# Denominator products over 32-column runs, and the expert loads issued by ScalarE during attention, in a decoder layer on eight cores

## The chip, the cores and the metric

The kernel runs on all 8 cores of one Trainium2 chip, two dies of four cores each. The metric is the device time in microseconds of the slowest core. Each core computes the output of its own 128 tokens and shares nothing with the others while it runs.

## The reference, cut to what matters

One decoder layer over 2 sequences of 512 tokens of width 128, in fp32. A self-attention with 16 heads of width 64 over 4 key heads comes first, then a cross-attention to 32 context tokens, then a block with a small self-attention (16 heads of width 8) and a mixture of 8 experts in which each token takes the one expert with the highest gate value.

```python
x = x + attn(_layernorm(x), Wq, Wk, Wv, Wo)       # 16 heads, rotary, a slope per head on the distance
x = x + xattn(_layernorm(x), ctx, W_q, W_k, W_v, W_o, b_o)
x = x + ffn(_layernorm(x), ...)                   # msa, then one of 8 experts per token
...
attn = softmax(q @ k.T / sqrt(64) + slopes * rel)
out  = (attn @ v).transpose(0, 2, 1, 3).reshape(b, l, 1024) @ Wo
...
h = gelu(einsum('td,edh->teh', xf, w1)); y = einsum('teh,ehd->ted', h, w2)
out = einsum('te,ted->td', one_hot(argmax(xf @ gate_w + gate_b)), y)
```

## The kernel before

**Stages.** Each core computes all 512 tokens of its sequence in the first two blocks, then its own 128 in the last. On the time axis of the profile: loads, first normalisation and first projections to about 24 us; the 16 heads of the first attention (v = 0 to 15) from there to about 131 us; its last pair and residual to 145; cross-attention to 162; the small self-attention to 188; normalisation, gate and experts to 213.

**The plan.** The first attention is a hand-written list, `PLAN`, that `attention_plan()` (line 84) builds. Each engine walks through the same list and takes the entries that are its own, in order; semaphores join the lists. The entries are: `sq` a tile of 128 queries by 512 keys, of which VectorE takes the maximum; `m` the row of maxima for a head; `st` a transposed tile of scores, of which ScalarE takes the exponential; `sum` the addition of a head's four exponential tiles, on GpSimd (into `psums`); `pv` the products with the values; `den` the denominators; `pvout` and `denout` ScalarE's copies of both results from the PSUM; `wo` the output projection; `rc` and `res` VectorE's reciprocal and its addition to the residual. `proj`, `swap`, `cos`, `sin`, `add`, `hi`, `lo` make the queries and keys of later heads, which are split into a high and a low part.

**The order around a denominator.** Heads come in pairs, p = 0 to 7. For p = 0 to 5 the products `den` (lines 601 to 604) follow `pv` and stand ahead of `st` (2p+3, 2); `denout` (1235) and `pvout` (1229) stand ahead of `st` (2p+3, 3). TensorE, ScalarE and VectorE are in order. `psums` holds, for each of a pair's two heads, 128 partitions by 512 columns, and query `t * 128 + q` of the head is column `t * 128 + q`. For each of four tiles of 32 output partitions, TensorE multiplies a block of ones with 32 values of q, all four t and both heads, 256 columns in the order q, j, t with t fastest. A transfer of SyncE (434) then turns the four rows into a column per query (`dcols`), which `rc` reads (952). The last two pairs go another way (597, 587), which the change doesn't touch.

**SyncE's list.** SyncE issues all transfers. In `PLAN` order it moves the high and low parts of queries into the operands (`high_operands`, 409, and `low_operands`, 417), the row of maxima of each head into `qaux` (`maximum_row`, 396, needed by `st` (n, 0)), the position rows (391), the denominators (434), and from head 6 on a small load per head (440). Behind the list stand the large loads of the last block: the two halves of `w1` into `warena` (445), `w2` into `w2s` (448) and `w_msa` into `prepw` (450). `warena` and `w2s` hold other things before: the projection weights until these are split (`a_whi`, `a_wlo`), and the position rows (`a_qaux`). `prepw` is free when the cross-attention's keys are prepared (`p_done`).

**Who waits for the loads.** `s_later` (160) counts the small loads and `w_msa`: GpSimd waits for it ahead of the mask conversion (1352), TensorE ahead of the small self-attention (756). ScalarE waits for `e_w2` behind its attention list (1241) and then splits w2 (1243). TensorE waits for `e_w1` ahead of the experts (811).

Of the kernel before, what the change touches and what calls it, by code (L numbers as in the profile page):

```python
# [17 lines left out]
P = 128  # L18
B, L, D = 2, 512, 128
QT = L // P  # L20
# [8 lines left out]
E, HID = 8, 512  # L29
# [49 lines left out]
LATE = 2  # L79
ROWS_PE = 1  # L80
LATER_AT = 6


def attention_plan():
# [103 lines left out]
def decoder_kernel(nc, x, mask, first_w, rest_w, cos_sin, w_v, wo_att, aux_q, aux_k, prep_w, prep_ctx, bo_x, ln_cols, w_msa, w_mv, w_proj, split_cols, gate_w, gate_b, expert_id, w1, w2, out):  # L188
    ctx = ExitStack()
    with ctx:  # L190
# [18 lines left out]
        ones = sb("ones", [P, HD])  # L209
# [6 lines left out]
        w1s = warena[:].rearrange("p (e h) -> p e h", e=E)  # L216
        w2s = sb("w2s", [P, HT, E * D])
# [13 lines left out]
        psums = sb("psums", [P, 4, L])  # L231
# [5 lines left out]
        dsb = sb("dsb", [P, L])  # L237
# [17 lines left out]
        wm = prepw[:].rearrange("p a h d -> p (a h d)").rearrange("p (g n c) -> p g n c", g=MG, n=2)  # L255
# [31 lines left out]
        def den_bank(p):  # L287
            return MISC[turn(("den", p))[0]] if p < PAIRS - 2 else ROWB
# [4 lines left out]
        s_later, s_wv, s_wo = sem("s_later"), sem("s_wv"), sem("s_wo")  # L293
# [4 lines left out]
        a_whi, a_wlo = sem("a_whi"), sem("a_wlo")  # L298
# [6 lines left out]
        a_qaux = [sem(f"a_qaux{s}") for s in range(2)]  # L305
# [4 lines left out]
        a_out, a_outs, a_den, a_dens = sem("a_out"), sem("a_outs"), sem("a_den"), sem("a_dens")  # L310
        a_rc, a_norm, a_last, a_lastres = sem("a_rc"), sem("a_norm"), sem("a_last"), sem("a_lastres")
        p_blk, p_done = sem("p_blk"), sem("p_done")
# [12 lines left out]
        e_w1, e_w2, e_w2hi, e_w2lo = (sem(f"e_{n}") for n in ("w1", "w2", "w2hi", "w2lo"))  # L325
# [45 lines left out]
        def _(sp):  # L371
# [51 lines left out]
            for e in PLAN:  # L423
# [14 lines left out]
                elif e[0] == "st" and e[2] == 1 and LATER_AT <= e[1] < LATER_AT + len(later):  # L438
                    dst, src = later[e[1] - LATER_AT]
                    sp.dma_start(dst[:], src).then_inc(s_later, 16)  # L440
            sp.wait_ge(a_whi, 2)
            sp.wait_ge(a_wlo, 2)
            for c in range(2):
                half = slice(c * E // 2, (c + 1) * E // 2)
                sp.dma_start(w1s[:, half], w1.rearrange("e d h -> d e h")[:, half]).then_inc(e_w1, 16)
            sp.wait_ge(a_qaux[0], 32)
            sp.wait_ge(a_qaux[1], 32)
            sp.dma_start(w2s[:], w2).then_inc(e_w2, 16)
            sp.wait_ge(p_done, 2)
            sp.dma_start(wm, w_msa).then_inc(s_later, 16)  # L450

            sp.wait_ge(e_acc, 1)
            sp.dma_start(out, acc[:, 0]).then_inc(s_out, 16)
# [4 lines left out]
        def _(pe):  # L458
# [35 lines left out]
            def attention(e):  # L494
# [3 lines left out]
                elif kind == "proj":  # L498
# [4 lines left out]
                    mb, done = (early_bank(i, turned), a_first) if i in EARLY else (take(e), a_misc[turn(e)[0]])  # L503
                    cols = slice(weight_block(i, turned) * P, (weight_block(i, turned) + 1) * P)

                    for w, xT in ((wlo, xhi), (whi, xhi), (whi, xlo)):
                        if xT is xlo:
                            pe.wait_ge(s_xlo, 1)
                        ins = nc.tensor.matmul(mb[:], w[:, cols], xT[:], start=(w is wlo), stop=(xT is xlo))  # L509
# [67 lines left out]
                elif kind == "den":  # L577
# [4 lines left out]
                    else:  # L582
# [15 lines left out]
                                                           ones[:, 0:1], start=not last or (t, j) == (0, 0), stop=not last)  # L598
                        ins.then_inc(a_den, 1)
                        return  # L600
                    sums = psums[:, 2 * (p % 2):2 * (p % 2) + 2].rearrange("k j (t q) -> k q j t", t=QT)
                    for n in range(4):
                        ins = nc.tensor.matmul(mb[32 * n:32 * n + 32, 0:2 * P], ones[:, 0:32], sums[:, 32 * n:32 * n + 32], start=True, stop=True)
                    ins.then_inc(done, 1)
                elif kind == "wo":
                    p = e[1]
# [538 lines left out]
        def _(act):  # L1145
# [20 lines left out]
            def attention(e):  # L1166
# [38 lines left out]
                elif kind == "hi1":  # L1205
                    i, kp = e[1], JOBS[e[1]][1]
                    act.wait_ge(a_qk, i + 1)
                    nc.scalar.copy(klohi[HD:P, 2 * kp + 1], qk[HD:P, i % 2])
                    nc.scalar.copy(khaux[0:HD, 2 * kp + 1], qk[HD:P, i % 2]).then_inc(a_khigh, 1)
                elif kind == "vout":  # L1210
                    b, before = turn(("v", e[1]))
                    act.wait_ge(a_misc[b], before + 1)
                    nc.scalar.copy(vst[:, 2 * e[1]:2 * e[1] + 2].rearrange("p t g d -> p (t g d)"), MISC[b][:]).then_inc(a_mfree[b], 1)
                elif kind == "m" and e[1] < ROWS_PE:
                    n = e[1]
                    act.wait_ge(a_m, n + 1)
                    nc.scalar.copy(qaux[MROW:MROW + 1, n % SLOTS].rearrange("o (q t) -> o t q", t=QT),
                                   ROWB[0:1, :].rearrange("o (t q) -> o t q", t=QT)).then_inc(a_mrow, 1)
                elif kind == "st":
                    n, t = e[1:]  # L1220
                    act.wait_ge(a_st, QT * n + t + 1)
                    if t == 0 and n >= 4:
                        act.wait_ge(a_psum, n - 3)
                    nc.scalar.activation(probs[:, n % 4, t], STB[t % 2][:], ACT.Exp, scale=HD ** -0.5).then_inc(a_exp, 1)  # L1224
                elif kind == "pvout":
                    p = e[1]
                    act.wait_ge(a_out, p + 1)
                    for cols in ((slice(0, L),) if p < PAIRS - 1 else (slice(0, L // 2), slice(L // 2, L))):
                        nc.scalar.copy(otsb[:, p % 2, cols], OUTB[:, cols]).then_inc(a_outs, 1)  # L1229
                elif kind == "denout":  # L1230
                    p = e[1]
                    act.wait_ge(a_misc[turn(("den", p))[0]], turn(("den", p))[1] + 1)
                    if p >= 1:
                        act.wait_ge(a_rc, p)
                    nc.scalar.copy(dsb[:, 0:2 * P], den_bank(p)[:, 0:2 * P]).then_inc(a_dens, 1)

            for e in PLAN:
                attention(e)


            act.wait_ge(e_w2, 16)
# [232 lines left out]
```

## Time and profile before

| | us |
|---|---|
| Median of 3 runs | 215.72 |
| Lowest, highest | 215.68, 216.27 |
| The profiled execution | 215.59 |
| Its span, core 1 (the slowest) | 213.7 |
| Spans of cores 0 to 7 | 211.5, 213.7, 210.8, 212.5, 211.8, 213.1, 212.3, 213.1 |
| Busy on core 1: TensorE, VectorE, ScalarE, GpSimd | 196.8, 131.2, 107.2, 102.3 |

The profile is of one execution. TensorE is called PE there, its weight load PEld, VectorE DVE, ScalarE ACT, GpSimd POOL, and SPq is SyncE's queue, whose rows are issues of transfers. An fp32 product is shown as two records. The granted clock is given as a share of full speed. Where a row counts several instructions (x2), they are merged, and its duration is that of all with their gaps.

### The profile page before, as it was taken

What the parts mean: (1) busy time and instruction counts of PE and PEld (TensorE: products, weight loads), DVE (VectorE), ACT (ScalarE), POOL (GpSimd) and SP (SyncE); (2) the same over time, 40 slices, a digit from 0 to 9 for tenths busy, and PEclk for the clock granted to TensorE, in tenths of its full rate; (3) what the DMA queues carried; (4) which work ended last, traced back from release to release, by engine and by line L of the source; (5) the groups of instructions that cost most, each with busy time, mean ns of one, the idle gap of its engine ahead of it and who ended that gap; (6) DMA issues with size and microseconds to landing.
All of it is one profiled execution on the core that took longest, in us unless ns stands there. A gap on an engine that the chain in (4) does not pass through costs nothing. (4 is left out here: it accounts for less than half of the span.)

```text
span 213.7 us, 3608 instructions; the slowest of 8 cores (210.8 to 213.7 us)
## 1 busy us (share of the span) xinstructions
PE 196.8 (92%) x1333; PEld 128.5 (60%) x1333; DVE 131.2 (61%) x293; ACT 107.2 (50%) x194; POOL 102.3 (48%) x85
## 2 busy tenths in 40 slices
PE   8589889999999999999999999997998899987994
PEld 8457667645547546465463656475885544466994
DVE  1489858985887929669375510347967887126324
ACT  2368878776966476555352633072223376750020
POOL 7242656497549747867585654046212890001000
PEclk9979999999999999999999996799999999999999
DMA  5973264660006521605300089900000000000000
GB/s 112 255 187 74 58 141 101 151 148 0 7 0 153 122 38 13 146 2 111 61 2 3 5 203 345 311 29 0 3 0 3 0 0 2 3 0 3 0 3 12
DMA packets 11142, 15.01 MB, mean 70 GB/s; under 512 B 4883, under 2 KB 6035, under 8 KB 10964
## 3 DMA queue, kind: packets, MB, share of 16 engines
q1 hardware_dynamic: 11124, 14.78, 28.2%
q8 instruction: 11, 0.18, 0.4%
q14 instruction: 7, 0.06, 0.1%
HBM read 8.36 MB, written 0.07 MB: 39 GB/s over the span
## 5 line engine op out<-in xcount | busy, mean ns | idle before, releaser
L943 DVE TENSOR_REDUCE mneg<-bank 128x1 fp32r<-128x512 f32 x64 | 42.8, 686 | 25.0 <-PE bank L534 24.2
L1224 ACT ACTIVATE probs<-bank 128x512 f32<-128x512 f32 x64 | 37.0, 603 | 34.3 <-PE bank L566 33.4
L1341 POOL TENSOR_TENSOR psums<-psums,probs 128x512 f32<-128x512 f32 x31 | 42.5, 1370 | 14.3 <-ACT probs L1224 12.6
L573 PE MATMUL bank<-probs,vst 128*64 128x512 f32 x128 | 32.6, 633 | 0.0
L534 PE MATMUL bank<-khaux,qaux 96*128 96x512 f32 x64 | 29.1, 462 | 2.4 <-DMA qaux<-qhi 1.0
L565 PE MATMUL bank<-qaux,khaux 97*128 97x512 f32 x64 | 28.9, 452 | 0.6 <-ACT probs L1224 0.6
L643 PE MATMUL bank<-onesb 128*128 128x128 bf16 x360 | 26.7, 234 | 1.5 <-DVE onesb L851 1.1
L1341 POOL TENSOR_TENSOR psums<-probs 128x512 f32<-128x512 f32 x16 | 20.5, 1284 | 11.9 <-ACT probs L1224 11.9
L643 PEld LDWEIGHTS bank<-onesb 128*128 128x128 bf16 x360 | 23.9, 106 | 3.5 <-DVE onesb L851 1.1
L566 PE MATMUL bank<-qfull,klohi 128*128 128x512 f32 x64 | 25.7, 402 | 0.0
L534 PEld LDWEIGHTS bank<-khaux,qaux 96*128 96x128 f32 x64 | 19.6, 309 | 9.8 <-DVE mneg L943 5.3
L565 PEld LDWEIGHTS bank<-qaux,khaux 97*128 97x128 f32 x64 | 12.2, 190 | 15.8 <-issue 12.0
L1187 ACT COPY rope_s<-bank 32x512 f32<-32x512 f32 x32 | 18.7, 584 | 3.4 <-PE bank L509 2.9
L573 PEld LDWEIGHTS bank<-probs,vst 128*64 128x64 f32 x128 | 8.1, 142 | 14.4 <-issue 10.5
L1331 POOL TENSOR_TENSOR qlo<-qk,qhi 128x512 fp32r<-128x512 f32 x7 | 9.0, 1285 | 10.5 <-ACT qhi L1203 10.5
L966 DVE SCALAR_TENSOR_TENSOR xres<-bank,rlast,xres 128x128 f32<-128x128 f32 x48 | 13.0, 344 | 0.5
L566 PEld LDWEIGHTS bank<-qfull,klohi 128*128 128x128 f32 x64 | 12.3, 192 | 1.2
L1069 DVE TENSOR_REDUCE mmax<-bank 128x1 fp32r<-128x512 f32 x16 | 10.9, 690 | 3.2 <-PE bank L726 3.1
L1289 ACT ACTIVATE probs<-bank 128x512 f32<-128x512 f32 x16 | 9.5, 595 | 3.3 <-PE bank L743 3.2
L934 DVE TENSOR_TENSOR qk<-rope_c,rope_s 128x512 f32<-128x512 f32 x10 | 10.5, 1050 | 0.1
L1229 ACT COPY otsb<-bank 128x512 f32<-128x512 f32 (+1 forms) x9 | 4.7, 535 | 10.0 <-PE bank L573 10.0
L726 PE MATMUL bank<-qfull 128*128 128x512 f32 x16 | 8.2, 520 | 1.2 <-DVE mmax L1069 1.2
(194 smaller groups left out, 292.1 us busy)
## 6 DMA issues: line engine op xcount, KB each, us to landing
qfull<-qhi SPq DMA_DIRECT2D x16, 128.0 KB, 2.4
qfull<-qlo SPq DMA_DIRECT2D x16, 128.0 KB, 2.4
warena<-in_w SPq DMA_DIRECT2D x2, 1024.0 KB, 9.4
w2s<-in_w SPq DMA_DIRECT2D x1, 2048.0 KB, 17.6
qaux<-qhi SPq DMA_DIRECT2D x15, 128.0 KB, 2.3
cossin<-in_cos_sin SPq DMA_DIRECT2D x1, 512.0 KB, 7.0
warena<-in_rest_w SPq DMA_DIRECT2D x1, 512.0 KB, 8.8
prepw<-in_prep_w SPq DMA_DIRECT2D x1, 512.0 KB, 10.3
```

What stands on the lines that cost most here:

```text
L534: nc.tensor.matmul(MAXB[t % 2][:], qaux[0:MROW, u].rearrange("k (q t) -> k t q", t=QT)[:, t], khaux[0:MROW, g], start=True, stop=True).the ...
L565: nc.tensor.matmul(STB[t % 2][:], khaux[0:MROW + 1, g, keys], qaux[0:MROW + 1, u], start=True, stop=False)
L566: nc.tensor.matmul(STB[t % 2][:], klohi[:, g, keys], qfull[:, u], start=False, stop=True).then_inc(a_st, 1)
L573: ins = nc.tensor.matmul(OUTB[HD * j:HD * j + HD, :], vst[:, t, p // 2], probs[:, (2 * p + j) % 4, t], start=(t == 0), stop=(t == QT - 1))
L643: nc.tensor.matmul(idle[:, 0:P], onesb[:], onesb[:], start=True, stop=True)
L934: nc.vector.tensor_tensor(qk[:, i % 2], rope_c[:, i % 2], rope_s[:, i % 2], ALU.add).then_inc(a_qk, 1)
L943: nc.vector.tensor_reduce(mneg[:, n % 2, t:t + 1], MAXB[t % 2][:], AX.X, ALU.max, negate=True).then_inc(a_mx, 1)
L966: ins = nc.vector.scalar_tensor_tensor(out=xres[:, t], in0=mb[j][:, t * P:(t + 1) * P], scalar=rlast[:, k, j, t:t + 1], in1=xres[:, t], op ...
L1069: nc.vector.tensor_reduce(mmax[:, n:n + 1], MAXB[n % 2][:], AX.X, ALU.max, negate=True).then_inc(m_mx, 1)
L1187: ins = nc.scalar.copy(rope_s[dst, i % 2], mb[src, :])
L1224: nc.scalar.activation(probs[:, n % 4, t], STB[t % 2][:], ACT.Exp, scale=HD ** -0.5).then_inc(a_exp, 1)
L1341: ins = nc.gpsimd.tensor_tensor(sums, probs[:, n % 4, 0] if t == 1 else sums, probs[:, n % 4, t], ALU.add)
```

## The change

It has two parts. In `den` the 256 columns that a product reads are ordered j, t, q with q fastest, so that they come in eight runs of 32 adjacent columns; ScalarE's copy of the result then writes into `dsb` in the order that it had before (q, then j and t), and the transfer behind it is the same. The four large loads are taken from the end of SyncE's list and issued by ScalarE, each behind the third exponential (t = 2) of a head: the halves of `w1` in heads 5 and 6, `w_msa` in head 8, `w2` in head 10, with the waits that SyncE had (ahead of `w1` only `a_wlo`; ScalarE itself counts `a_whi`).

```diff
--- before.py
+++ after.py
@@ -79,6 +79,7 @@
 LATE = 2
 ROWS_PE = 1
 LATER_AT = 6
+WEIGHTS_AT = (5, 6, 8, 10)
 
 
 def attention_plan():
@@ -438,16 +439,6 @@
                 elif e[0] == "st" and e[2] == 1 and LATER_AT <= e[1] < LATER_AT + len(later):
                     dst, src = later[e[1] - LATER_AT]
                     sp.dma_start(dst[:], src).then_inc(s_later, 16)
-            sp.wait_ge(a_whi, 2)
-            sp.wait_ge(a_wlo, 2)
-            for c in range(2):
-                half = slice(c * E // 2, (c + 1) * E // 2)
-                sp.dma_start(w1s[:, half], w1.rearrange("e d h -> d e h")[:, half]).then_inc(e_w1, 16)
-            sp.wait_ge(a_qaux[0], 32)
-            sp.wait_ge(a_qaux[1], 32)
-            sp.dma_start(w2s[:], w2).then_inc(e_w2, 16)
-            sp.wait_ge(p_done, 2)
-            sp.dma_start(wm, w_msa).then_inc(s_later, 16)
 
             sp.wait_ge(e_acc, 1)
             sp.dma_start(out, acc[:, 0]).then_inc(s_out, 16)
@@ -598,9 +589,9 @@
                                                            ones[:, 0:1], start=not last or (t, j) == (0, 0), stop=not last)
                         ins.then_inc(a_den, 1)
                         return
-                    sums = psums[:, 2 * (p % 2):2 * (p % 2) + 2].rearrange("k j (t q) -> k q j t", t=QT)
+                    sums = psums[:, 2 * (p % 2):2 * (p % 2) + 2].rearrange("k j (t q) -> k (j t) q", t=QT)
                     for n in range(4):
-                        ins = nc.tensor.matmul(mb[32 * n:32 * n + 32, 0:2 * P], ones[:, 0:32], sums[:, 32 * n:32 * n + 32], start=True, stop=True)
+                        ins = nc.tensor.matmul(mb[32 * n:32 * n + 32, 0:2 * P], ones[:, 0:32], sums[:, :, 32 * n:32 * n + 32], start=True, stop=True)
                     ins.then_inc(done, 1)
                 elif kind == "wo":
                     p = e[1]
@@ -1232,10 +1223,27 @@
                     act.wait_ge(a_misc[turn(("den", p))[0]], turn(("den", p))[1] + 1)
                     if p >= 1:
                         act.wait_ge(a_rc, p)
-                    nc.scalar.copy(dsb[:, 0:2 * P], den_bank(p)[:, 0:2 * P]).then_inc(a_dens, 1)
+                    nc.scalar.copy(dsb[:, 0:2 * P].rearrange("k (m n) -> k n m", m=32),
+                                   den_bank(p)[:, 0:2 * P].rearrange("k (n m) -> k n m", m=32)).then_inc(a_dens, 1)
+
+            def expert_weights(n):
+                if n == 0:
+                    act.wait_ge(a_wlo, 2)
+                if n < 2:
+                    half = slice(n * E // 2, (n + 1) * E // 2)
+                    act.dma_start(w1s[:, half], w1.rearrange("e d h -> d e h")[:, half]).then_inc(e_w1, 16)
+                elif n == 2:
+                    act.wait_ge(p_done, 2)
+                    act.dma_start(wm, w_msa).then_inc(s_later, 16)
+                else:
+                    for s in range(2):
+                        act.wait_ge(a_qaux[s], 32)
+                    act.dma_start(w2s[:], w2).then_inc(e_w2, 16)
 
             for e in PLAN:
                 attention(e)
+                if e[0] == "st" and e[2] == 2 and e[1] in WEIGHTS_AT:
+                    expert_weights(WEIGHTS_AT.index(e[1]))
 
 
             act.wait_ge(e_w2, 16)
```

## Rows read from the trace of the kernel before

**Rows 1.** Stage of core 1: us, busy PE PEld DVE ACT POOL, clock, DMA, GB/s

```profile
60.00:121.00 61.00, 60.65 (x309) 33.48 (x308) 41.09 (x86) 33.57 (x63) 41.17 (x32) 1.00 0.28 57
```

**Rows 2.** Waits of TensorE and ScalarE, 45 to 131 us: total, times, longest

```profile
PE bank L565 <- ACT probs L1224: 0.6, 2, 0.4
PE bank L534 <- DVE mneg L943: 0.2, 1, 0.2
ACT probs L1224 <- PE bank L566: 32.6, 19, 3.5
```

**Rows 3.** Timeline of core 1: start, us, engine, line, operation [idle before, releaser]

```profile
88.88 1.94 PE L573 MATMUL bank<-probs,vst 128*64 128x512 f32 x8
90.74 1.25 PE L603 MATMUL bank<-psums,ones 128*32 128x256 f32 x8
91.93 0.19 PEld L565 LDWEIGHTS bank<-qaux,khaux 97*128 97x128 f32 x1 [1.03 <-issue]
...
174.56 0.43 PE L751 MATMUL bank<-probs,psums 128*32 128x128 f32 x8
174.91 0.19 PEld L726 LDWEIGHTS bank<-qfull 128*128 128x128 f32 x1 [0.20 <-issue]
```

**Rows 4.** Timeline of core 1 behind pair 0's product

```profile
50.71 0.60 ACT L1224 ACTIVATE probs<-bank 128x512 f32<-128x512 f32 x1 [1.67 <-PE bank L566]
...
56.18 0.50 PE L565 MATMUL bank<-qaux,khaux 97*128 97x512 f32 x1 [0.39 <-ACT probs L1224]
```

**Rows 5.** Groups of ScalarE by line, shapes apart: count, busy us, mean ns, idle before

```profile
L1235 ACT COPY dsb<-bank 128x256 f32<-128x256 f32 x6 | 2.4, 393 | 0.0
L1286 ACT CAST qfull<-bank 1x512 fp32r<-1x512 f32 x4 | 2.3, 575 | 4.3 <-PE bank L733 4.2
L1217 ACT CAST qaux<-bank 1x512 fp32r<-1x512 f32 x1 | 1.1, 1062 | 0.0
```

**Rows 6.** Timeline of core 1 around pair 1's product (63.48)

```profile
63.53 1.14 SPq L409 DMA_DIRECT2D qaux<-qhi  x2
65.44 0.60 ACT L1224 ACTIVATE probs<-bank 128x512 f32<-128x512 f32 x1 [0.70 <-PE bank L566]
66.65 0.31 PEld L534 LDWEIGHTS bank<-khaux,qaux 96*128 96x128 f32 x1 [0.20 <-issue]
67.21 0.59 SPq L434 DMA_DIRECT2D dcols<-dsb  x1
70.97 0.18 DVE L952 RECIPROCAL rlast<-dcols 128x8 f32<-128x8 f32 x1
```

**Rows 7.** Transfers: issues, KB, median us to landing; last row: row of maxima, least/median/most

```profile
qaux<-qhi SPq DMA_DIRECT2D x15, 128.0 KB, 2.3
prepw<-in_w_msa SPq DMA_DIRECT2D x1, 512.0 KB, 18.2
DMA to landing us min/median/max: 1.9/2.1/3.7
```

**Rows 8.** Timeline of core 1: issues of SyncE, and head 12's first score tile

```profile
101.52 0.58 SPq L396 DMA_DIRECT2D qaux<-mneg  x1
106.46 0.47 PE L565 MATMUL bank<-qaux,khaux 97*128 97x512 f32 x1
...
121.47 0.93 SPq L445 DMA_DIRECT2D warena<-in_w  x2
122.99 1.54 SPq L450 DMA_DIRECT2D prepw<-in_w_msa  x1
```

**Rows 9.** Timeline of core 1 in the tail

```profile
140.99 3.90 ACT L1243 CAST qaux<-w2s 128x1024 fp32r<-128x1024 f32 x4
145.38 0.72 POOL L1361 TENSOR_TENSOR rstd<-vareps,minus_half 128x2 f32<-128x2 f32 x1 [1.75 <-DVE vareps L999]
```

**Rows 10.** Stage 130 to 136 us on core 1, then on core 2

```profile
130.00:136.00 6.00, 6.00 (x26) 3.20 (x28) 2.16 (x8) 0.94 (x2) 2.48 (x2) 0.50 1.08 339
130.00:136.00 6.00, 6.00 (x37) 3.27 (x35) 2.16 (x8) 0.00 (x0) 1.10 (x1) 0.78 0.96 291
```

## The prediction

> **What bounds the kernel now.** The view by stages comes first [rows 1]: from 60 to 121 us TensorE is busy 60.65 of 61 us at the full granted clock, VectorE and GpSimd 41 each, ScalarE 34. The waits come next [rows 2]: in the 86 us from 45 to 131 TensorE waited 0.8 us in all for others, while ScalarE waited 32.6 us for TensorE's score tiles, in 19 waits of 1.7 us in the mean. So in heads 3 to 13 a microsecond taken off TensorE's own list is a microsecond off the span, unless something that doesn't move with it is late next. The third view is the timeline around one denominator product (pair 3), beside products that also use 32-wide column tiles [rows 3]. Last come the transfers [rows 6 to 8], and what the next stage waits for [rows 9].
>
> The profiled execution took 215.59 us (span 213.7 on core 1, so 1.9 outside it); the median of the runs is 215.72. The two stand 0.13 apart and I work against 215.59.
>
> **The products.** Six pairs (0 to 5) have four fp32 products of 256 columns each, one to each 32-column tile of the array, two records each. In [rows 3] those of pair 3 start at 90.74 and the next weights load at 91.93: they hold TensorE for 1.19 us. The later attention output (L751) also has four fp32 products on four 32-wide tiles, but of 128 adjacent columns: 174.56 to 174.91, so 0.35 us. For 256 columns I add what 128 columns more cost in the 512-column products ahead of pair 3: 88.88 to 90.74 is 1.86 us for two steps, 0.93 a step, 0.23 for each 128 columns. Estimate for the new form: 0.35 + 0.23 = 0.58 us, a saving of 0.61 a pair. That four tiles run beside one another at this rate is what L751 shows; what the old form has beyond it is that neighbouring columns lie 512 bytes apart. The new form reads runs of 32 adjacent columns, which no product of this trace does. Its bounds: 0.58 (the trace has nothing that streams faster) and 1.19 (no gain); more than that I exclude, since no two neighbouring columns come to lie further apart than now. I take 0.58, because 31 of 32 steps are like those of L751.
>
> The Trainium skill (Advanced Engine Details and Errata, SBUF Cachelines) says that reads keep full performance while consecutive accesses hit one 16-byte line, of which at least two hits are needed. By it runs of 32 fp32 values go at full rate and the sum stays the one above, and the form of now pays at each column; the trace agrees as far as 1.19 us stand against an estimate of 0.58.
>
> **Where the saving passes.** The product of pair p stands ahead of the third score tile of head 2p+3, and ScalarE's and VectorE's work behind it starts from that tile, so the tail mostly moves along. Two pairs are different.
>
> Pair 0: from 50.71 ScalarE works without a gap (exponentials, two copies, two key copies, a swap) up to the exponential for which TensorE waits 0.39 us before 56.18 [rows 4]. The chain begins with the tile behind the product, so 0.61 earlier, but the denominator copy is in it. That copy (L1235) takes 0.393 us [rows 5]. In the new order it writes with a step of 8 elements. The nearest row is L1217, a copy of 512 elements that writes with a step of 4: 1.062 us, against 0.575 for one of the same size into adjacent elements (L1286) [rows 5]; 0.487 / 512 = 0.95 ns an element, 0.24 us for 256. Bounds 0.39 (no cost) and 0.88 (twice that surplus); I take 0.63. Pair 0 gives 0.61 - 0.24 = 0.37. For pairs 1 to 5 the 0.24 goes into ScalarE's waits [rows 2].
>
> Pair 1: SyncE issues the two moves of the next heads' high parts from 63.53 on, 0.57 apart, and they land 2.3 us after issue [rows 6, 7], so at 66.4. The maximum tile that needs them (head 8) loads its weights at 66.65, after an idle 0.20 of the loading port [rows 6]; a maximum tile with nothing to wait for shows none. The moves hang on a copy that ScalarE ended before the product began, so they come no sooner. Of pair 1's 0.61 I count nothing; bounds 0 and 0.61.
>
> Pairs 2 to 5: 4 x 0.61 = 2.44.
>
> **The loads.** Taken away: four issues at the end of SyncE's list, on which nothing is due afterwards but the output; nothing gained. What waited for the loads in the tail was GpSimd's mask conversion, until 141.2; it then still stood idle 1.75 us before it took up VectorE's variance at 145.38. ScalarE's split of w2 began at 140.99 right behind its last output copy, with no wait [rows 9]. So earlier landing gives nothing there either; late there are the residual sums and the statistics.
>
> Added: four issues on ScalarE behind the third exponential of heads 5, 6, 8 and 10; their waits (weights split, prepared keys, position rows) are met long before. SyncE's issues of the w1 halves take 0.47 us each, its longest, with three loads queued ahead, 1.54 [rows 8]; at the other end stands nothing, if the issue runs while the exponential does. Behind it in heads 6, 8 and 10 is only the fourth exponential; in head 5 also the output copy, the denominator copy and head 6's first exponential. ScalarE's mean wait of 1.7 us a head [rows 2] takes up 0.47 and the copy's 0.24; with 1.54 up to 0.1 would be left over. I take 0.
>
> New is the traffic: 4.5 MB that ran when no operand was on its way now share the transfer engines with the moves of attention. They took from 121.47 to 122.99 + 18.2 = 141.2, 19.7 us [rows 7, 8], 0.23 MB a us, so each half of w1 runs 4.4 us and w2s 8.8. A row of maxima takes 2.1 us to land, and at worst 3.7, the one issued next behind the load of wos [rows 7]. A small move beside a load thus costs between nothing and the rest of the load. Most have room: the row of head 12, issued at 101.52, would land at 103.6 and is asked for at 106.46 [rows 8]. I take 0, and keep the other ends for the rivals.
>
> **Sum.** 0.37 + 0 + 2.44 = 2.8 us; 215.59 - 2.8 = **212.8 us**.
>
> **The rivals.**
> *Moves slowed by loads: 214.6 us.* If a small move beside a load takes 1.6 us more (3.7 against 2.1), the high parts for head 8 land at 68.0: the first w1 load is issued behind the exponential of 65.44, while they are on their way. That is 1.6 us of TensorE's path. Pair 1's denominator columns (issued 67.21, so there at 69.3, used at 70.97 [rows 6]) have 1.4 us left after the longer copy: 0.2 more, as VectorE's reciprocal stands ahead of its maxima. 2.8 - 1.8 = 1.0 left. For it: these moves never ran beside 1 MB. Against: most of their own time is over by then.
>
> The Trainium skill (DMA: Bandwidth & Descriptors, Issuing engines are not separate DMA queues) says that transfers issued by either engine run on the same 16 engines and interleave; by that rule a queue of its own shields nothing, and this rival's mechanism is at work. What it makes of the time is the 214.6 above.
>
> *Moves held behind a whole load, slower: 217.6 us.* If a small move waits for every byte issued before it, w2s (issued near 98.2, 8.8 us and some 2 to land) holds head 12's row of maxima until 109.0, where it would be asked for at 105.9: 3.1 us. The first half of w1 (66 + 4.4 + 2 = 72.4) holds pair 1's columns past their use at 71.0: 1.5 more. 4.6 lost against 2.8 gained is 1.8 slower. It decides from the point where the row of head 12 takes over 4.3 us to land. Against it: the move behind wos lost 1.6 us, not the load's own whole time.
>
> *The change doesn't do what it says: 215.8 us.* If the four tiles or a jump after 32 columns set the 1.19 us, nothing is gained and the longer copy costs pair 0's 0.24.
>
> *Another half-clock stretch: 211.5 us.* In 130 to 136 us core 1 has a granted clock of 0.50 (1.2 GHz, the lower level) throughout, core 2 of 0.78 [rows 10], each behind a run of one-column products. All starts move by up to 2.8 us, so where the stretch falls can move too. Core 1 would gain 6 x (0.78 - 0.50) = 1.7 us of full-clock work with core 2's, but other cores are then the slowest; I allow 1.3 either way.
>
> **How the numbers follow.** Forecast 0.58, slowed moves 0.18, held moves 0.08, no gain 0.08, shorter half-clock stretch 0.08. A measurement of this kernel can't tell less than 0.3% (0.65 us) from no change. Faster: 0.58 + 0.08 + 0.15 of the slowed moves = 0.81; same: their other 0.03 and no gain, 0.11; slower: 0.08. The range goes from 211.2 (a shorter stretch with some of pair 1's 0.61) to 215.0 (slowed moves with a few tenths of ScalarE's issues) and leaves out 0.16 above it.
>
> **What would show it.** Right: the next load 0.55 to 0.62 us behind the start of each product; the copy near 0.63; a wait of some 0.5 us of head 8's first maximum tile for the high parts; the stretch from pair 0's product to head 15 shorter by 2.8 us; transfer engines idle after 121 us. Wrong: products above 1 us; a wait of head 12's score tile or of a reciprocal on a transfer; issues on ScalarE above 1 us, with waits for exponentials in heads 5 and 6; and a tail after 131 us that gets shorter by more than the clock tells, for then I missed a wait there.

## The result, and the profile after

The changed kernel took **229.78 us** (median of 4 runs, 229.38 to 230.38) against 216.0 before on the same chip: 1.0639 times as long, with a 95% interval of 1.0606 to 1.0673. I had forecast 212.8 and a range up to 215.0. The profiled execution took 229.62 us; its slowest core is core 3, with a span of 227.8, and all rows of after are of that core unless another is named; rows of before are of core 1. Each core's time axis starts at its own first instruction.

The part of the forecast that was about TensorE came out. The timeline around pair 1's product [rows 3, 6]:

```profile
63.17 0.64 PE L594 MATMUL bank<-psums,ones 128*32 128x256 f32 x8
63.74 0.19 PEld L556 LDWEIGHTS bank<-qaux,khaux 97*128 97x128 f32 x1 [0.41 <-issue]
64.52 0.45 ACTq L1234 DMA_DIRECT2D warena<-in_w  x1
66.41 0.60 PE L525 MATMUL bank<-khaux,qaux 96*128 96x512 f32 x1 [0.45 <-DMA qaux<-qhi]
67.87 0.68 SPq L435 DMA_DIRECT2D dcols<-dsb  x1
68.59 0.80 SPq L397 DMA_DIRECT2D qaux<-mneg  x1
69.51 0.39 ACTq L1234 DMA_DIRECT2D warena<-in_w  x1
80.77 0.20 DVE L943 RECIPROCAL rlast<-dcols 128x8 f32<-128x8 f32 x1 [10.24 <-DMA dcols<-dsb]
81.06 0.76 PE L556 MATMUL bank<-qaux,khaux 97*128 97x512 f32 x1 [8.58 <-issue]
```

The product holds TensorE for 0.57 us (63.17 to 63.74) in place of 1.19. Pair 1's gain is taken back by the wait for the high parts (0.45), as forecast. Then two small moves are late. The columns of pair 1, 4 KB issued at 67.87, are there only at 80.77: 12.9 us, against at most 3.8 before (67.21 to the use at 70.97), and VectorE stands idle for 10.24 us. Head 7's row of maxima, 2 KB issued at 68.59, lands 12.4 us later, at 80.97. In the kernel before it landed 3.0 us behind its issue and was asked for 2.1 us after that:

```profile
67.84 0.52 SPq L396 DMA_DIRECT2D qaux<-mneg  x1
72.93 0.50 PE L565 MATMUL bank<-qaux,khaux 97*128 97x512 f32 x1
```

TensorE's score tile of 81.06, which needs this row, starved for 8.58. "issue" in that tile's line hides the reason: the semaphore that the profile saw last was no data's. It is the row of maxima that the tile waits for, and not the columns: on all eight cores this tile begins 0.09 to 0.10 us behind the landing of the row, also on core 4, where the columns are there at 72.37, the row at 74.23 and the tile begins at 74.33. Later the same happens to head 12's row of maxima [rows 8], which lands 8.5 us behind its issue:

```profile
106.08 0.35 ACTq L1241 DMA_DIRECT2D w2s<-in_w  x1
110.93 0.58 SPq L397 DMA_DIRECT2D qaux<-mneg  x1
119.69 0.72 PE L556 MATMUL bank<-qaux,khaux 97*128 97x512 f32 x1 [4.84 <-DMA qaux<-mneg]
```

The waits of the core over its whole span (total, times, longest) against [rows 2], and its stages against [rows 1] (columns as there):

```profile
DVE rlast L943 <- DMA dcols<-dsb: 12.1, 2, 10.2
PE bank L556 <- issue: 8.6, 1, 8.6
PE bank L556 <- DMA qaux<-mneg: 4.8, 1, 4.8
```

```profile
60.00:121.00 61.00, 46.83 (x228) 26.54 (x226) 33.61 (x68) 28.18 (x53) 33.09 (x26) 0.91 0.55 134
80.00:82.00 2.00, 0.94 (x2) 0.83 (x3) 1.14 (x5) 0.00 (x0) 0.00 (x0) 0.50 0.97 207
84.00:86.00 2.00, 2.00 (x7) 0.85 (x8) 1.11 (x2) 1.91 (x4) 0.10 (x1) 0.60 0.04 1
120.00:122.00 2.00, 2.00 (x10) 1.26 (x10) 0.69 (x1) 0.60 (x1) 0.00 (x0) 0.50 0.00 0
122.00:124.00 2.00, 2.00 (x15) 1.71 (x14) 0.00 (x0) 0.02 (x1) 0.00 (x0) 0.71 0.00 0
```

TensorE is busy for 46.83 of the 61 us that it filled before. Each long wait costs a second time: behind it the granted clock stands at 0.50 (1.2 GHz, the lower of its two levels). From 81.06 to 86 the lost work is 0.94 x 0.5 + 2 x 0.5 + 2 x 0.4 = 2.3 us, from 119.69 to 124 it is 0.31 x 0.5 + 2 x 0.5 + 2 x 0.29 = 1.7. The sum from the span of before: 213.7 - 2.8 + 8.6 + 4.8 + 4.0 = 228.3, for 227.8 measured (213.7 is core 1's span; from core 3's own, 212.5, the sum gives 227.1).

Transfers and the copy against [rows 7] and [rows 5] (issues, KB, median us to landing; then the landings of the row of maxima and of w1's halves, least, median, most; then the copy's group):

```profile
warena<-in_w ACTq DMA_DIRECT2D x2, 1024.0 KB, 11.9
w2s<-in_w ACTq DMA_DIRECT2D x1, 2048.0 KB, 10.6
DMA to landing us min/median/max: 1.9/2.6/12.4
DMA to landing us min/median/max: 10.2/11.9/13.5
L1226 ACT COPY dsb<-bank 128x256 f32<-128x256 f32 x6 | 4.1, 684 | 0.0
```

Pair 0 [rows 4], first before and then after, and the tail [rows 9]:

```profile
48.77 1.24 PE L603 MATMUL bank<-psums,ones 128*32 128x256 f32 x8
...
48.84 0.64 PE L594 MATMUL bank<-psums,ones 128*32 128x256 f32 x8
55.88 0.50 PE L556 MATMUL bank<-qaux,khaux 97*128 97x512 f32 x1 [0.61 <-ACT probs L1215]
155.08 3.89 ACT L1251 CAST qaux<-w2s 128x1024 fp32r<-128x1024 f32 x4
```

From the start of pair 0's product to the tile that waits for the exponential it was 7.41 us before (48.77 to 56.18) and is 7.04 now (48.84 to 55.88): pair 0 gained 0.37. The split of w2 begins 14.1 us later than before (140.99), as much as the span is longer (14.1): the tail moved as a whole, and all of the loss lies ahead of it.

The stretch in which it happens, in steps of 2 us. First the changed kernel (the last two columns are the busy share of the core's transfer engines and GB/s), then, from the kernel with the new products alone (first experiment below), the same heads without loads:

```profile
64.00:66.00 2.00, 1.96 (x8) 1.26 (x7) 1.25 (x3) 1.83 (x5) 1.92 (x3) 1.00 0.58 131
66.00:68.00 2.00, 1.59 (x17) 1.28 (x17) 2.00 (x4) 1.08 (x3) 1.92 (x2) 1.00 0.19 8
68.00:70.00 2.00, 2.00 (x10) 1.54 (x9) 2.00 (x4) 1.20 (x3) 0.78 (x1) 1.00 0.65 115
70.00:72.00 2.00, 2.00 (x10) 0.78 (x9) 0.53 (x1) 0.97 (x2) 1.94 (x2) 1.00 1.03 351
...
78.00:80.00 2.00, 0.00 (x0) 0.00 (x0) 0.00 (x0) 0.00 (x0) 0.00 (x0) 0.50 1.08 240
```

```profile
64.00:66.00 2.00, 1.84 (x8) 1.19 (x6) 1.37 (x3) 1.83 (x5) 1.92 (x3) 1.00 0.79 178
66.00:68.00 2.00, 1.75 (x18) 1.41 (x19) 2.00 (x3) 0.94 (x3) 1.92 (x2) 1.00 0.91 208
...
72.00:74.00 2.00, 2.00 (x9) 1.48 (x8) 2.00 (x5) 0.60 (x1) 1.84 (x3) 1.00 0.90 203
```

Without a load the engines already reach a share of 0.9 at some 205 GB/s, twice in these 12 us: these are the moves of the next heads' high and low parts, six of 128 KB each time, 1.5 MB. With w1's 2 MB that makes 3.5 MB. With loads they stand at a share of 1 or a little more from 70 to 82 us. That is the load on the road that I had not added up.

Within that stretch the moves do not all end together. The first half of w1 (issued 64.52) is there 10.2 us later, at 74.8, the second (69.51) after 13.5, at 83.0. The four moves of high and low parts that SyncE issued from 64.41 to 66.28, just ahead of the columns and of head 7's row, took 7.3 to 10.1 us in place of 2.4; the last of them landed at 76.4. On the other seven cores the columns took 6.2 to 8.7 us and head 7's row 6.1 to 8.5; the row landed 0.2 to 0.4 us behind the last of these four moves, and 5.1 to 6.5 us ahead of the second half of w1. Core 3 is the exception, with 4.6 us behind the last of the four and 2.0 ahead of the second half. Head 12's row landed 0.2 to 0.3 us behind the last of the six moves issued ahead of it on all eight cores. So, core 3's row for head 7 apart, these small moves land right behind the larger moves that SyncE issued ahead of them, and those take 7 to 10 us beside a load.

### The profile page after: what moved, and what is told of

It is laid out like the page before. It is cut to its first block and busy times, and to the rows that moved or that the text cites. A ratio compares the mean times of both kernels' runs of the same rounds, so it can differ in the third digit from the quotient of the medians.

```text
span 227.8 us, 3607 instructions; the slowest of 8 cores (216.6 to 227.8 us)
## 1 busy us (share of the span) xinstructions
PE 196.7 (86%) x1333; PEld 130.2 (57%) x1333; DVE 130.8 (57%) x293; ACT 108.4 (48%) x194; POOL 101.4 (45%) x85
## 5 line engine op out<-in xcount | busy, mean ns | idle before, releaser
L1349 POOL TENSOR_TENSOR psums<-psums,probs 128x512 f32<-128x512 f32 x31 | 41.8, 1349 | 12.7 <-ACT probs L1215 11.4
L556 PE MATMUL bank<-qaux,khaux 97*128 97x512 f32 x64 | 29.6, 462 | 14.2 <-issue 8.6
L525 PE MATMUL bank<-khaux,qaux 96*128 96x512 f32 x64 | 29.7, 472 | 2.5 <-DMA qaux<-qhi 1.4
L557 PE MATMUL bank<-qfull,klohi 128*128 128x512 f32 x64 | 26.5, 414 | 0.0
L634 PE MATMUL bank<-onesb 128*128 128x128 bf16 x360 | 25.1, 226 | 1.5 <-DVE onesb L842 1.1
L634 PEld LDWEIGHTS bank<-onesb 128*128 128x128 bf16 x360 | 22.4, 102 | 3.5 <-DVE onesb L842 1.1
L1339 POOL TENSOR_TENSOR qlo<-qk,qhi 128x512 fp32r<-128x512 f32 x7 | 8.9, 1276 | 10.5 <-ACT qhi L1194 10.5
L925 DVE TENSOR_TENSOR qk<-rope_c,rope_s 128x512 f32<-128x512 f32 x10 | 9.6, 957 | 0.1
## 6 DMA issues: line engine op xcount, KB each, us to landing
warena<-in_w ACTq DMA_DIRECT2D x2, 1024.0 KB, 11.9
```

Source lines behind the costliest of these rows:

```text
L525: nc.tensor.matmul(MAXB[t % 2][:], qaux[0:MROW, u].rearrange("k (q t) -> k t q", t=QT)[:, t], khaux[0:MROW, g], start=True, stop=True).the ...
L556: nc.tensor.matmul(STB[t % 2][:], khaux[0:MROW + 1, g, keys], qaux[0:MROW + 1, u], start=True, stop=False)
L557: nc.tensor.matmul(STB[t % 2][:], klohi[:, g, keys], qfull[:, u], start=False, stop=True).then_inc(a_st, 1)
L634: nc.tensor.matmul(idle[:, 0:P], onesb[:], onesb[:], start=True, stop=True)
L925: nc.vector.tensor_tensor(qk[:, i % 2], rope_c[:, i % 2], rope_s[:, i % 2], ALU.add).then_inc(a_qk, 1)
L1349: ins = nc.gpsimd.tensor_tensor(sums, probs[:, n % 4, 0] if t == 1 else sums, probs[:, n % 4, t], ALU.add)
```

## The experiments

**1. The two halves of the change, one at a time.** The new products and copy alone; the loads' new places alone.

```diff
 e1_order_only: as the change, but WEIGHTS_AT and expert_weights left out, SyncE's list as before
 e2_loads_only: as the change, but with
-                    sums = psums[...].rearrange("k j (t q) -> k (j t) q", t=QT)
+                    sums = psums[...].rearrange("k j (t q) -> k q j t", t=QT)
```

> Only the order of the denominator products and ScalarE's copy change; the four large loads stay at the end of SyncE's list. Theory A (the loads cost all of the loss, the order gives what the prediction's sum says): 0.37 + 0 + 4 x 0.61 = 2.8 us faster than before, near 213.2 where before runs at 216.0. Theory B (the longer copy, 0.69 us in the changed kernel's profile, delays exponentials and moves): about as before, 215.5 to 217. Theory C (shorter products let small moves come due too soon even without loads): slower than before.

> Only the four loads move to ScalarE, products and copy as before. Theory A: the whole loss and the 2.8 us that the order gave, so 230 + 2.8 = 232 to 233. Theory B or C: between 216 and 225.

The products alone: **212.96 us** against 215.8, ratio 0.9866 (0.9807 to 0.9925). The loads alone: **229.43** (228.4 to 229.79), ratio 1.0628 (1.0567 to 1.069). So the whole loss belongs to the loads. Together with them the products gain nothing, where 2.8 us had been expected (232 to 233 for the loads alone). A reason would be that TensorE then waits on a transfer whatever it did before; no run tested it. The forecast's 212.8 was the time of the first half of the change, which hits it.

**2. Which load.** Only w1's halves early, then only w2 early; the others at the end of SyncE's list.

```diff
 e3_w1_early
-WEIGHTS_AT = (5, 6, 8, 10)
+WEIGHTS_AT = (5, 6)
 e4_w2_early
-WEIGHTS_AT = (5, 6, 8, 10)
+WEIGHTS_AT = (10,)
```

> The changed kernel, but only the halves of w1 are issued by ScalarE (heads 5 and 6); w2 and w_msa are issued at the end of SyncE's list. In the changed kernel's profile (core 3) the reciprocal of pair 1 waited 10.2 us for its columns beside the two halves of w1, and head 12's score tile 4.8 us for the row of maxima beside w2. If each wait belongs to the loads on which it falls: 213.2 + 9 to 11 = 222 to 224 on the slowest core. If any queue of ScalarE's is at fault, whatever it carries: near 229.

> The changed kernel, but only w2 is issued by ScalarE (head 10); w1 and w_msa are issued at the end of SyncE's list. By the waits of the changed kernel's profile: 213.2 + 4 to 7 = 217 to 220. If any load on ScalarE's queue is at fault whatever its size and place: near 229.

w1 alone: 223.42 us (218.25 to 224.74). w2 alone: 221.83 (220.22 to 221.99), ratio 1.0267. Against 213.0 these are 10.5 and 8.9; the second is more than the 4 to 7 that had been expected. The four runs of w1 alone lie 6.5 us apart, so its part is known only roughly. The sum, 19.4, is more than the 16.8 of all together; the core that loses most by one need not be the one that loses most by the other, which would explain it, but was not tested. With w2 alone the wait sits where the rival of held moves had put it, on head 12's row of maxima, but for longer. The timeline of its core 7 (w2s issued at 95.98, the row landing 9.0 us behind its issue):

```profile
102.23 0.58 SPq L397 DMA_DIRECT2D qaux<-mneg  x1
...
111.48 0.77 PE L563 MATMUL bank<-qaux,khaux 97*128 97x512 f32 x1 [6.72 <-DMA qaux<-mneg]
```

**3. Is it ScalarE's queue?** The loads at the same places, but issued by SyncE; and all by ScalarE, but late, behind the second exponential of head 14.

```diff
 e5_sync_queue
+                sp.wait_ge(a_exp, QT * WEIGHTS_AT[n] + 3)
-                    act.dma_start(w1s[:, half], ...)
+                    sp.dma_start(w1s[:, half], ...)
 e6_scalar_late
-                if e[0] == "st" and e[2] == 2 and e[1] in WEIGHTS_AT:
-                    expert_weights(WEIGHTS_AT.index(e[1]))
+                if e == ("st", H - 2, 1):
+                    for n in (0, 1, 3, 2):
+                        expert_weights(n)
```

> The changed kernel with the four large loads at the same places in time (SyncE waits for the third exponential of heads 5, 6, 8, 10), but issued by SyncE. Theory A (what counts is that megabytes are in flight beside the small moves, whoever issued them): 228 to 232. Rival Q (a queue of its own is what goes wrong: the load on ScalarE's queue is preferred to the moves on SyncE's): moves issued ahead of a load on one queue land first, so the columns of pair 1 wait for the first half of w1 alone, and the loss shrinks by half or more: 218 to 223.

> The changed kernel with all four loads issued by ScalarE, behind the second exponential of head 14, about where SyncE issued them before. Theory A: no small move of the attention is due any more, so as the order-only kernel, 212.5 to 214. If issuing on ScalarE's queue costs in itself (its time, or the order of its work): above 215.

Early by SyncE: **228.76**, ratio 1.0617 (1.0579 to 1.0655), as slow as the change. VectorE waits 3.0 to 5.8 us for the columns, depending on the core (2.7 to 10.2 in the change); TensorE waits 2.1 to 4.5 for head 7's row (1.4 to 8.6) and 4.2 to 6.7 for head 12's (3.6 to 7.0). The places are not quite the same: the second half of w1 goes out at 71.0 to 74.3 us, behind other moves of SyncE's list, where ScalarE issued it at 67.6 to 69.9. Late by ScalarE: **214.93**, ratio 0.9932 (0.989 to 0.9973), with no wait of TensorE on a transfer beyond the 0.4 for pair 1's high parts. What costs the 17 us is the time of the loads, not the queue.

The late loads miss the 212.5 to 214 that had been expected, and are about 2 us above the products alone. Their trace shows where at least part of it goes. The four issues stand in a row on ScalarE (118.04 to 122.21, core 2), the next exponential begins late, and TensorE waits for it. On five cores this last wait is 0.7 to 2.0 us, on three 0.2 as with the products alone:

```profile
122.25 1.08 ACT L1215 ACTIVATE probs<-bank 128x512 f32<-128x512 f32 x2 [3.62 <-issue]
...
123.00 0.47 PE L556 MATMUL bank<-qaux,khaux 97*128 97x512 f32 x1 [1.99 <-ACT probs L1215]
```

That the queue makes no difference to the time agrees with what the Trainium skill (DMA: Bandwidth & Descriptors, Issuing engines are not separate DMA queues) says: transfers run on the same 16 engines whoever issues them.

**4. Is it the size in flight?** All loads early, but in 18 pieces of 256 KB, one behind the first and one behind the third exponential of heads 5 to 13; then w1 alone in four loads of 512 KB behind heads 5 to 8 (against two of 1 MB, 223.42).

```diff
 e7_pieces
+                    act.dma_start(w1s[:, n], w1.rearrange("e d h -> d e h")[:, n]).then_inc(e_w1, 16)
...
+                if e[0] == "st" and e[2] % 2 == 0 and 5 <= e[1] < 14:
+                    expert_piece(2 * (e[1] - 5) + e[2] // 2)
 e10_w1_quarters
-                    half = slice(n * E // 2, (n + 1) * E // 2)
+                    half = slice(n * E // 4, (n + 1) * E // 4)
-WEIGHTS_AT = (5, 6)
+WEIGHTS_AT = (5, 6, 7, 8)
```

> The changed kernel with the 4.5 MB cut into 18 pieces of 256 KB, issued by ScalarE behind the first and third exponential of heads 5 to 13, one each 3.3 us. At 0.23 MB a us one takes 1.1 us. Theory A, with the length in flight as what holds a move: each small move is held 1 to 2 us at most, and most have more room than that: 213 to 216. If what counts is that a load lies in the queues at all: 222 or more.

> The same kernel with w1 as before in runs of 2 KB, but cut into four loads of 512 KB behind heads 5, 6, 7 and 8 (about 4 us apart). A piece of 256 KB landed in 2.8 to 3.3 us and 1 MB in 8.3 to 11.9. If a small move is held for the length of the one load in flight, quarters land in 4.5 to 6.5 us, no move takes over 7, and the time is 214 to 217.5. If what counts is the sum of bytes issued around the waiting moves (two halves follow each other by 4 us as well), small moves still take 8 us or more and the time is 220 to 224.

Pieces: **214.12**, ratio 0.9927 (0.9891 to 0.9963). Quarters: **215.18** (212.74 to 218.75), ratio 0.9964 (0.9922 to 1.0005), 8 us under the median with halves and 3 under their lowest run. The longest waits of its slowest core (7), and the landing of the quarters:

```profile
DVE rlast L948 <- DMA dcols<-dsb: 4.6, 2, 2.7
PE bank L561 <- issue: 2.2, 1, 2.2
warena<-in_w ACTq DMA_DIRECT2D x4, 512.0 KB, 5.6
```

Landing against size: 256 KB in about 3 us, 512 KB in 4.6 to 5.6, 1 MB in 7.9 to 11.9 (medians of the eight cores). The bytes are the same; what counts for the small moves is how much is in flight around them at a time. TensorE's wait for head 7's row is at most 2.2 us with quarters and 2.4 with pieces, against 7.9 with halves. Still, the pieces are no gain over the products alone, as that wait is left.

**5. Is it the length of the load's runs?** w1 stored so that each half is 128 runs of 8 KB in place of 512 of 2 KB.

```diff
 e9_w1_long_rows (on the kernel with w1's halves early)
-                    act.dma_start(w1s[:, half], w1.rearrange("e d h -> d e h")[:, half])
+                    act.dma_start(w1s[:, half], w1[:, half])
...
-    o["w1"] = a["L0_ffn_w1"]
+    o["w1"] = a["L0_ffn_w1"].transpose(1, 0, 2)
```

> The kernel with the new order and only the two halves of w1 early (223.42 us), but with w1 stored expert-by-expert within each row of the model dimension, so that each half is 128 runs of 8 KB and not 512 runs of 2 KB. Same bytes, same places. Theory L (what holds the small moves is the length of the load in flight, whose landing grows with the number of runs that it is cut into): w1's halves land in about 6 us in place of 11.9 (w2s, 2 MB in runs of 16 KB, landed in 9.3 to 12.0, so half of it), the score tile of head 7 or pair 1's reciprocal waits at most 3 us, 216 to 219 us. Rival B (it is the bytes alone, or their source, that hold the moves): halves land in 8 to 12 us as before and the time stays at 222 to 224.

221.34 (219.51 to 223.34), ratio 1.0201 (1.0154 to 1.0248); the halves land in 7.8 to 10.8 us, where with short runs it was 7.9 to 11.6. That is 2 us under the median with short runs (218.25 to 224.74), where theory L wanted 4.4 to 7.4. The two ranges overlap, so no gain by the longer runs is shown. Its core 3 still waits:

```profile
DVE rlast L948 <- DMA dcols<-dsb: 12.0, 2, 10.1
PE bank L561 <- issue: 9.6, 1, 9.6
```

**6. Could a later use cover it?** The reciprocal and the residual sums of pair 1 three tiles later, with w1's halves early.

```diff
 e8_w1_late_use
-        put(v + 2, 3, ("rc", p), ("res", p))
+        put(*((v + 3, 2) if p == 1 else (v + 2, 3)), ("rc", p), ("res", p))
```

> As the kernel with w1 alone early, but VectorE's reciprocal and residual of pair 1 stand three tiles later in the list, ahead of the third tile of head 7 instead of the fourth of head 6, some 4 us later in time. Theory A (the loss of w1 is the wait of the reciprocal for the columns, and what stands behind it on VectorE): the wait shrinks by those 4 us, so 223.4 falls to 217 to 220. If the loss is elsewhere (exponentials, operands of the next heads): stays above 222.

222.66 us (218.57 to 224.46) against 223.42: my expectation of 217 to 220 missed. The wait for the columns is gone on all cores, and the time is the same, for head 7's score tile starves as before (timeline of core 0):

```profile
68.65 0.75 SPq L397 DMA_DIRECT2D qaux<-mneg  x1
69.96 0.38 ACTq L1239 DMA_DIRECT2D warena<-in_w  x1
...
80.92 0.76 PE L561 MATMUL bank<-qaux,khaux 97*128 97x512 f32 x1 [7.95 <-issue]
```

Its row of maxima, 2 KB issued 0.68 us behind the columns (67.97), takes 12.2 us to land, and the tile begins 0.09 us behind it. So VectorE's wait for the columns cost the kernel nothing that this run can show; TensorE's wait is for the row. Every small move of these heads is held, and slack is worth something only for the one that TensorE waits for last.

**7. Is the memory outside the core needed for it?** At w1's two places as many bytes are moved from the core's own memory. w1 itself is left out, so the experts' first products work on other numbers.

```diff
 e12_local_source (on the kernel with w1's halves early)
+                    for c, src in enumerate((whi, wlo)):
+                        dst = warena[:, (2 * n + c) * 1024:(2 * n + c + 1) * 1024]
+                        act.dma_start(dst, src[:, 0:1024].bitcast(F32)).then_inc(e_w1, 16)
-                    act.dma_start(w1s[:, half], ...).then_inc(e_w1, 16)
```

> The kernel with the new order and only w1's halves early, but at those two places as many bytes (two transfers of 512 KB each, from the split attention weights in the core's own memory) go into the place of w1, so w1 itself isn't loaded and the experts' first products work on other numbers. The kernel with the real halves took 223.42 us and one core of each neighbouring pair (0 and 1, 2 and 3, and so on) was longer than the other by several us in every run. Theory E (the core's own transfer engines, which stood at a share of 0.97 to 1.09 for 12 us, hold the small moves): moves inside the core ran at some 205 GB/s at a share of 0.9, slower than the load, so 220 to 226 us, on all eight cores alike. Rival H (what is short is the memory outside the core, which two neighbours share): nothing comes from there in these heads, so small moves land within 3 us, the spans of neighbours differ by under 3 us and the time is 213 to 216.

**221.39** (218.82 to 221.77), ratio 1.0291 (1.0219 to 1.0363). But for one load of 2 KB (`lncols`), nothing comes from outside the core in heads 5 and 6, and the small moves are held all the same; on core 7, with the row of maxima landing 9.2 us behind its issue:

```profile
68.54 0.81 SPq L435 DMA_DIRECT2D dcols<-dsb  x1
69.39 1.52 SPq L397 DMA_DIRECT2D qaux<-mneg  x1
...
77.21 0.20 DVE L948 RECIPROCAL rlast<-dcols 128x8 f32<-128x8 f32 x1 [7.71 <-DMA dcols<-dsb]
78.70 0.76 PE L561 MATMUL bank<-qaux,khaux 97*128 97x512 f32 x1 [7.26 <-issue]
```

So the memory outside the core is not needed for it. What is left are the transfer engines and the core's own memory, which no run takes apart. "On all cores alike" missed: see the last section.

**8. The best version.** The products and the copy alone again, beside the kernels of 4 and 5.

> The new order of the products and of the copy alone, all large loads at the end of SyncE's list as before, timed again on another day's chip: it measured 212.96 us against 215.8 (0.9866). Both theories expect the same 212.5 to 213.5, and that it stays the fastest of the kernels tried: under the 214.1 and 214.9 of those with loads in pieces and with loads late.

**212.33 us** (211.52 to 214.08) against 215.54 (213.83 to 216.9), ratio 0.9857 (0.9821 to 0.9894). It beats both kernels, 3.2 us below the one before and 17 below the changed one. From 45 to 131 us TensorE has one wait on a transfer, the one that the forecast had named for pair 1 (timeline of core 1):

```profile
68.12 0.59 PE L534 MATMUL bank<-khaux,qaux 96*128 96x512 f32 x1 [0.43 <-DMA qaux<-qhi]
```

## Why the prediction was wrong

**Products: right.** Forecast 0.58 us a product, measured 0.57; that runs of 32 columns stream like adjacent ones was the choice, and it held.

**Copy: a little mis-sized.** Forecast 0.63, measured 0.684 in the mean (bounds 0.39 to 0.88). Pair 0 gave the 0.37 all the same. Pair 1's wait for the high parts is 0.45, where about 0.5 was named. The sum of 2.8 us is what the products alone bring: 2.8 in one set of runs, 3.2 in another.

**Loads taken from the end: right.** The tail is not shorter with early landing; it moved along by 14.1 us.

**ScalarE's issues: right for this kernel.** They took 0.35 to 0.45 us each, and SyncE in ScalarE's place gave 228.76 against 229.78. Four in a row are not free: with the loads late they held up an exponential by 3.6 us on core 2.

**Traffic: this step failed.** It said "Most have room [...] I take 0, and keep the other ends for the rivals". Measured on core 3: 8.6 and 4.8 us of TensorE's wait, for the rows of maxima of heads 7 and 12, and 4.0 of half clock behind them, some 17 us. Four parts of the step's working were wrong.
- "Most have room" was checked for head 12's row alone. Head 7's row had 2.1 us to spare (there at 70.8, asked for at 72.93), and it is the one with the largest wait.
- The load's duration was the bytes of one load over 0.23 MB/us, 4.4 us a half. In the tail nothing else runs. In heads 5 and 6 1.5 MB of high and low parts pass the same engines, which the trace of before showed as transfer share in the attention stage and which I did not add up. 3.5 MB at 0.23 are 15 us from 64.5 on, so until 80; measured: 82. That gives the length of the busy stretch. It does not give the landing of a small move in it.
- A small move was taken by itself, at 2.1 us. But on most cores it lands right behind the moves that SyncE issued ahead of it, and those need 7 to 10 us beside a load. The kernel before had a sign of it: the row issued at 88.18, behind six moves of 128 KB and with no large load near, took 3.6 us. Counting all bytes issued ahead, head 12's row comes behind 2 MB of w2 and 0.75 MB of parts: 2.75 / 0.23 = 12 us from w2's issue, for 12.1 to 15.4 measured on the eight cores. For head 7's row 1 MB and 0.5 give 6.5 us, and with 2 to land 8.5, for 9.3 to 11.6 measured on seven cores and 16.5 on core 3. The second half of w1 has a part in it. Where it went out just ahead of the row (cores 1, 3 and 4 of experiment 5, by 0.2 to 0.4 us), the row landed 0.3 us behind it. Here it went out 0.9 us behind the row on core 3; what it does then is not settled, as no run has the first half alone.
- The worst landing of before, 3.7 us behind wos, was taken as the bound of what a load does to a small move. wos has 512 KB. The quarters and pieces show what that row was worth: beside 256 or 512 KB at a time the longest wait for the columns was 2.8 us, beside 1 MB halves it was 10.

**The rival "held behind a whole load"** had the sign, head 12's row as a place, and the mechanism in its main part: the bytes issued ahead. It left out the high and low parts among these bytes, and its other place was wrong: it named pair 1's columns, where TensorE waits for head 7's row. Its prices were 3.1 and 1.5 us, and its chance 0.08. Measured on core 3 they were 4.8 and 8.6. It left out the clock: behind both waits TensorE worked for 3 to 5 us at half speed. Nor did it follow the move to the slowest of the eight cores: cores 0 and 2, with spans of 216.6 and 217.4, are within 2 us of its 217.6, which is a span of 215.7. (By its own terms, 215.59 + 1.8, the rival's time is 217.4.)

**"Slowed moves"** priced pair 1's high parts at 1.6 us: they were on their way before the load began and weren't late at all.

What is settled: the loss is the early loads' alone, whatever queue issues them and wherever their bytes come from; it falls with the size that is in flight. What stays open is why the row on core 3 came 4.6 us behind the moves ahead of it, where on seven cores it was 0.2 to 0.4, and what the transfer engines do to put small moves there at all.

The Trainium skill (DMA: Bandwidth & Descriptors, Queues, rings and completion order) says that a transfer's completion is signalled by a write that comes after every earlier write of that engine, over all its queues. Small moves that land right behind the larger ones issued ahead of them fit this; no run here took it apart.

## What to carry to other kernels

Before a large load is moved beside latency-bound small transfers, add up all bytes that are issued ahead of each small move, the kernel's own transfers included, over the measured rate. Then take as its worst case the end of the whole busy stretch: here seven cores were well ahead of that, and the slowest, which sets the time, came within 3 us of it. Look at the room of every small move that TensorE waits for, not of one. Where the room is too short, leave the load late, or cut it: here 256 KB at a time is nearly harmless, and two halves of 1 MB cost 10 us in the median. An early load is only worth anything if somebody waits for it at the end, and here nobody did. And when a wait shows no data as its end, compare its end with the landings of all that the instruction reads, on several cores.

## What the runs showed of the hardware

**Neighbouring cores differ while large moves are in flight.** In all four runs of the changed kernel, one core of each pair (0 and 1, 2 and 3, 4 and 5, 6 and 7) is 2.0 to 10.7 us longer than the other, 7.1 in the mean; in the profiled execution of before it is 0.8 to 2.2, and with the products alone 1.6 to 1.8 in the mean and 4.6 at most. The spans by core of the changed kernel's second run are 225.2 and 219.5, 226.8 and 218.6, 220.6 and 224.9, 217.5 and 228.2, so which of the two it is changes. So "shares nothing" holds for the cores' data, not for their transfers. The trace shows what core 3 lacked in the profiled one. Core 2 in the same stretch of its own time axis, and then core 0 of before in the tail, beside core 1 in [rows 10]:

```profile
66.00:68.00 2.00, 2.00 (x21) 1.79 (x21) 2.00 (x3) 0.28 (x2) 1.76 (x2) 1.00 1.00 339
68.00:70.00 2.00, 2.00 (x9) 1.18 (x9) 1.59 (x3) 2.00 (x4) 0.88 (x1) 1.00 1.09 346
...
130.00:136.00 6.00, 6.00 (x35) 3.38 (x35) 2.16 (x8) 0.60 (x1) 1.78 (x2) 0.73 1.00 296
```

Core 2 moves 339 and 346 GB/s while core 3 moves 8 and 115; the former waits 3.1 us for its columns, the latter 10.2. With the bytes from the core's own memory the pairs still differ, by 4.6 us in the mean, so it isn't the outer memory alone that would have to be shared. That the two take turns is how these rows look; it was not tested by a run of its own.

The Trainium skill (DMA: Bandwidth & Descriptors, Where 436 GB/s comes from) says that 32 transfer engines, 16 to a core, are joined two to one onto 16 ports, and that these are the bottleneck, at 435 GB/s. If this were what two neighbours share, they could not move more than that together. In the tail of the kernel before core 0 moved 296 and core 1 339 GB/s from 130 to 136 us, 635 together if their time axes agree, so this reading does not fit the trace. What the neighbours share stays open.

**Behind both long waits TensorE worked at half clock.** After the waits of 8.58 and 4.84 us the granted clock stood at 0.50 for 3 to 5 us of work. In the changed kernel this is 4.0 of the 17 us lost.
